# Another order of the work inside a step of a two-cell recurrence: VectorE's stage sums ahead of the GRU's gate products, the GRU's candidate and update later

## The chip, the cores and the metric

The program runs on one core of a Trainium2 chip. The metric is the device time of one execution in microseconds. Five engines matter here: TensorE (PE for its matmuls, PEld for its weight loads), VectorE (DVE), ScalarE (ACT), GpSimd (POOL) and SyncE (SP). Each works through its own instructions in order, and semaphores tie them together.

## The reference, cut to what matters

The model adds four layers to a stream x of 4 sequences, 512 steps and 512 features. The first two are recurrences over the 512 steps; the last two are attention layers and are not touched. Cut to the recurrences:

```
x = x + L0(cond, cond, x, coupling, bias)              # an oscillator, fourth-order Runge-Kutta
x = x + L1(cond, x, W_ih, W_hh, b_ih, b_hh)            # a GRU

def derivative(q, p, drive):                           # L0, four times in a step
    dq = q - q**3 / 3 - p + drive + tanh(q) @ coupling.T + bias
    dp = EPSILON * (q + ALPHA - BETA * p)
# q_next = clip(q + DT/6 * (dq1 + 2*dq2 + 2*dq3 + dq4)), p_next alike

def cell(h, x):                                        # L1, once in a step
    i_r, i_z, i_n = split(x @ W_ih + b_ih)
    h_r, h_z, h_n = split(h @ W_hh + b_hh)
    r, z = sigmoid(i_r + h_r), sigmoid(i_z + h_z)
    n = tanh(i_n + r * h_n)
    return (1 - z) * n + z * h
```

## The kernel before, in words

`recurrence` runs both cells at once: in one pass of the loop the oscillator does step t and the GRU does step t-17, on what the oscillator put out for that step. Features lie on 128 partitions in K = 4 blocks, so that a state of 4 sequences is a tile of 128 x 16. Steps go in chunks of CH = 8. Chunks 0 and 1 (16 steps) run without the GRU, chunks 2 to 63 (496 steps) with both cells, and the last 16 steps are the GRU alone. Chunks 4 to 63 lie in a loop of 6 passes of 80 steps.

A step of the oscillator has four stages s = 0 to 3, each with one product with `coupling` in float16 parts: `pe_low` (L166, 16 matmuls: low part of the weights by the high part of tanh) and `pe_high` (L188, 16 matmuls: high part of the weights by both parts of tanh). Below, LOW and HIGH are these two blocks with the number of the stage. Around a stage's products: VectorE adds the product up in two halves (`add_up`, L437), ScalarE takes tanh of each half in float16 (L267) and of the whole in float32 (L271) and the square (L275), and VectorE makes the low part of tanh (`tanh_low`, L415), the cubic term (`cube`, L421) and the part of the sum without the product (`without_product`, L429). LOW waits for the float16 tanh, HIGH for `tanh_low`. After stage 3 the state is clipped (L473), which releases the first linear part on GpSimd (L291, then L294) and the square on ScalarE.

The GRU's 96 matmuls with `w_hh` (L199, 48 with the low part of the weights, then 48 with the high part) are dealt out behind HIGH of stages 0, 1 and 2 as the table `GRU_AFTER` says; the block behind stage 0 waits for the parts of the new state h. 18 matmuls of the input product (L211, called GI below) stand behind HIGH 3. The GRU's gates on VectorE are four pieces of a generator, `gru_gates`: the first and second sum (L380, L384), the product r * h_n (L388, M1 below) and the sum with i_n (L391, M2). In between ScalarE takes the sigmoids (L283) and 1 - z (L285). `gru_candidate` is ScalarE's tanh of M2 (L237). `gru_update` has three pieces: (1 - z) * n (L360, ON below), the float16 high part of h with h itself (L364, L365), and the low part of h (L368).

No planner sets the order: each engine does its instructions in the order in which the Python code of `pe_step`, `act_step`, `pool_step` and `dve_step` issues them. The places that the change touches are `pe_gru`, the calls of `gru_candidate` in `act_step`, and the order of calls in `dve_step`, where the pieces of the two generators and the drive for the next step (L442) stand between the oscillator's work.

Of the kernel before, what the change touches and what calls it, by code (L numbers as in the profile page):

```python
# [7 lines left out]
ACT, ALU, AX = mybir.ActivationFunctionType, mybir.AluOpType, mybir.AxisListType  # L8

B, T, D, P = 4, 512, 512, 128  # L10
K = D // P
# [5 lines left out]
G3 = 3 * K  # L17
WSCALE = 256.0
# [54 lines left out]
def recurrence(nc, ctx, sems, phase_block, XT, q0, coupling, bias0, w_ih, w_hh, b_ih, b_hh, hn_bias, x, later):  # L73
# [13 lines left out]
    WH = [sb(f"w_hh_{n}", [P, K, 3 * D], F16) for n in ("hi", "lo")]  # L87
    stage_w = sb("stage_w", [P, K, 3 * D])
    biasq = sb("biasq", [P, S])
# [47 lines left out]
    def at(t):  # L137


        return XT[:, ds((t + 1) * S, S)]  # L140
# [14 lines left out]

    gru_list = [(m, k, w) for w in (1, 0) for m in range(G3) for k in range(K)]
    gi_list = [(m, w, x, k) for m in range(G3) for w, x in ((0, 0), (0, 1), (1, 0)) for k in range(K)]
    GRU_AFTER = (32, 36, 28, 0)
    GI_STEP = len(gi_list) // CH

    def pe_low(z, s):
        c, prev = sets[z], sets[1 - z]
# [30 lines left out]
    def pe_gru(z, lo, hi):  # L193
        c = sets[z]
        if lo == 0:
            nc.tensor.wait_ge(c["hx_ready"], 1)
        for n in range(lo, hi):
            m, k, w = gru_list[n]
            r = nc.tensor.matmul(PG[:, m * 8:m * 8 + 8], WH[w][:, k, m * P:(m + 1) * P], HX[:, k, :],  # L199
                                 start=(n == 0), stop=(n == len(gru_list) - 1), skip_group_check=True)  # L200
        if hi == len(gru_list):
            r.then_inc(c["gates_done"], 1)
# [31 lines left out]
    def gru_candidate(z):  # L234

        nc.scalar.wait_ge(sets[1 - z]["m2_ready"], 1)
        nc.scalar.activation(NN[:, :], M2[:, :], ACT.Tanh).then_inc(sets[z]["nn_ready"], 1)  # L237
# [13 lines left out]
    def act_step(z, t, osc, gru, xs=None):  # L251
        c, prev = sets[z], sets[1 - z]
        if isinstance(t, int) and t == T:
            nc.scalar.wait_ge(prev["clipped"], 1)
            nc.scalar.mul(QOUT[:, :], Q[0][z][:, :], 1 / SUM[3]).then_inc(c["out_ready"], 1)
        if gru and not osc:
            gru_candidate(z)
        for s in range(4):
            if osc:
                q = Q[s][z] if s else RAW  # L260
                held = SUM[s - 1]
                for i, (a, b) in enumerate(half):
                    if s == 0:
                        nc.scalar.wait_ge(prev["q_ready"], 7 + i)
                    else:
                        nc.scalar.wait_ge(c["q_ready"], 2 * s - 1 + i)
                    nc.scalar.activation(TX[s % 2][:, a:b, 0:B], kcols(q, a, b).rearrange("p (k b) -> p k b", b=B),  # L267
                                         ACT.Tanh, scale=1 / held).then_inc(c["hi_ready"], 1)
                    if gru and s == 0 and i == 0:
                        gru_candidate(z)  # L270
                nc.scalar.activation(T32[:, :], q[:, :], ACT.Tanh, scale=1 / held).then_inc(c["t32_ready"], 1)  # L271
                if s == 0:

                    nc.scalar.wait_ge(prev["clipped"], 1)
                nc.scalar.activation(SQ[:, :], Q[s][z][:, :], ACT.Square,  # L275
                                     scale=(WSCALE / 3 / held ** 3) ** 0.5).then_inc(c["sq_ready"], 1)
                if s == 0:
                    nc.scalar.mul(QOUT[:, :], Q[0][z][:, :], 1 / held).then_inc(c["out_ready"], 1)
            if xs is not None and s < 3:
                gates_in(z, s, xs)  # L280
            if gru and s == 3:
                nc.scalar.wait_ge(c["s2_ready"], 1)
                nc.scalar.activation(RZ[:, 0:2 * S], S2[:, 0:2 * S], ACT.Sigmoid).then_inc(c["rz_ready"], 1)  # L283
                nc.scalar.wait_ge(c["rz_ready"], 1)
                nc.scalar.activation(OMZ[:, :], RZ[:, S:2 * S], ACT.Copy, scale=-1.0, bias=1.0)  # L285
# [108 lines left out]
    def dve_step(z, t, j, osc, gru, xs=None):  # L394
# [12 lines left out]
        def gru_part(work):  # L407
            if gru:
                next(work)
# [3 lines left out]
        def tanh_low(s):  # L413
            nc.vector.wait_ge(c["t32_ready"], s + 1)
            nc.vector.tensor_tensor(TX[s % 2][:, :, B:2 * B], T32[:, :].rearrange("p (k b) -> p k b", b=B),  # L415
                                    TX[s % 2][:, :, 0:B], ALU.subtract).then_inc(c["lo_ready"], 1)

        def cube(s):
            rate = ((SUM[0] + WSCALE) / SUM[3], WSCALE / SUM[0], WSCALE / SUM[1], (SUM[3] / 3 + WSCALE) / SUM[2])[s]
            nc.vector.wait_ge(c["sq_ready"], s + 1)  # L420
            stt(CUBE[:, :], SQ[:, :], rate, Q[s][z][:, :], ALU.subtract, ALU.mult).then_inc(c["cube_done"], 1)  # L421

        def without_product(s):
            nc.vector.wait_ge(c["cube_done"], s + 1)
            if s == 0:
                nc.vector.wait_ge(prev["lin"], 8)
            else:
                nc.vector.wait_ge(c["lin"], 2 * s)
            nc.vector.tensor_tensor(PRE, LIN[z][:, s, :].rearrange("p (h x) -> p h x", h=2), halves(CUBE),  # L429
                                    ALU.subtract).then_inc(c["pre_ready"], 1)  # L430
# [6 lines left out]
            nc.vector.tensor_reduce(kcols(out, *half[i]), TERMS[i], AX.X, ALU.add).then_inc(c["q_ready"], 1)  # L437

        for s in range(4):
            if s == 0:  # L440

                stt(DRIVE[1 - z][:, :], at(t + 1), WSCALE, biasq[:, :], ALU.mult, ALU.add).then_inc(c["drive_ready"], 1)  # L442
                gru_part(update)
                tanh_low(s)
                gru_part(update)
                cube(s)
                gru_part(update)
                without_product(s)
            elif s < 3:
                tanh_low(s)  # L450
                cube(s)
                without_product(s)
                if s == 2:

                    nc.vector.wait_ge(c["lin"], 4)
                    nc.vector.sem_clear(ranges[1 - z])
            else:

                nc.vector.wait_ge(c["lin"], 6)
                nc.vector.wait_ge(c["q_ready"], 6)  # L460
                stt(PNEW[:, :], Q[3][z][:, :], COEF_P, LIN[z][:, 4, :], ALU.mult, ALU.add).then_inc(c["p_new"], 1)  # L461
                tanh_low(s)
                cube(s)
                gru_part(gates)
                without_product(s)
                gru_part(gates)
                gru_part(gates)
            add_up(s, 0)
            if s == 3:
                gru_part(gates)  # L470
            add_up(s, 1)
        nc.vector.wait_ge(c["q_ready"], 8)
        nc.vector.tensor_scalar(Q[0][1 - z][:, :], RAW[:, :], CLAMP * SUM[3], -CLAMP * SUM[3], ALU.min, ALU.max  # L473
                                ).then_inc(c["clipped"], 1)

    block = phase_block

# [1214 lines left out]
```

## Time and profile before

| | |
|---|---|
| time, median of 3 runs | 6318.1 us (6316.9 to 6326.14) |
| the profiled execution, its own time | 6329.55 us |
| span of its profile, first to last instruction | 6327.6 us |
| TensorE's granted clock, mean of the span | 0.963 |
| matmuls: busy share of the span | 89% (5647.4 us) |
| weight loads | 70% (4441.5 us) |
| VectorE | 61% (3882.0 us) |
| ScalarE | 40% (2549.9 us) |
| GpSimd | 37% (2327.5 us) |

The recurrence takes the first three fifths of the span. Its steps are all alike apart from the first in a chunk and the loop's turns, so that one step, read closely, stands for hundreds. In a row of the timeline the first number is the start in microseconds from the start of the span and the second the duration; then come engine, line, operation, what is written and read, and how many instructions are merged into the row.

### The profile page before, as it was taken

What the parts mean: (1) busy time and instruction counts of PE and PEld (TensorE: products, weight loads), DVE (VectorE), ACT (ScalarE), POOL (GpSimd) and SP (SyncE); (2) the same over time, 40 slices, a digit from 0 to 9 for tenths busy, and PEclk for the clock granted to TensorE, in tenths of its full rate; (3) what the DMA queues carried; (4) which work ended last, traced back from release to release, by engine and by line L of the source; (5) the groups of instructions that cost most, each with busy time, mean ns of one, the idle gap of its engine ahead of it and who ended that gap; (6) DMA issues with size and microseconds to landing.
All of it is one profiled execution on the core that took longest, in us unless ns stands there. A gap on an engine that the chain in (4) does not pass through costs nothing. (4 is left out here: it accounts for less than half of the span.)

```text
span 6327.6 us, 323051 instructions
## 1 busy us (share of the span) xinstructions
PE 5647.4 (89%) x135392; PEld 4441.5 (70%) x135392; DVE 3882.0 (61%) x18227; ACT 2549.9 (40%) x12703; POOL 2327.5 (37%) x7530
## 2 busy tenths in 40 slices
PE   4999999999999999999999985777677999999599
PEld 4999999999998999999999983222243555555244
DVE  5666666666666666666666654555536777777633
ACT  2444444444444444444444432443223555555311
POOL 3455545454554455455544531000002333333300
PEclk9999999999999999999999998888878999999799
DMA  3000000000000000000000000000012444443100
GB/s 116 5 5 5 5 5 5 5 5 6 5 5 5 5 5 5 5 5 5 5 5 5 5 4 16 10 16 20 20 41 54 77 79 86 86 81 66 62 14 13
DMA packets 329857, 154.33 MB, mean 24 GB/s; under 512 B 281136, under 2 KB 318000, under 8 KB 327216
## 3 DMA queue, kind: packets, MB, share of 16 engines
q1 hardware_dynamic: 328368, 133.41, 9.4%
q8 instruction: 1065, 17.45, 1.2%
q14 instruction: 424, 3.47, 0.2%
HBM read 49.46 MB, written 4.19 MB: 8 GB/s over the span
## 5 line engine op out<-in xcount | busy, mean ns | idle before, releaser
L166 PE MATMUL osc<-tanh_parts,coupling_lo 128*128 128x4 f16 x32768 | 1184.0, 166 | 164.5 <-ACT tanh_parts L267 109.4
L188 PE MATMUL osc<-tanh_parts,coupling_hi 128*128 128x8 f16 x32768 | 1178.8, 168 | 35.8 <-issue 4.0
L166 PEld LDWEIGHTS osc<-tanh_parts,coupling_lo 128*128 128x128 f16 x32768 | 1042.3, 104 | 216.1 <-ACT tanh_parts L267 136.5
L267 ACT ACTIVATE tanh_parts<-q 128x8 f16<-128x8 f32 x3072 | 523.3, 206 | 1620.6 <-DVE q L437 1620.2
L188 PEld LDWEIGHTS osc<-tanh_parts,coupling_hi 128*128 128x128 f16 x32768 | 1035.3, 104 | 74.4 <-DVE tanh_parts L415 62.6
L199 PE MATMUL gates<-h_parts,w_hh_lo 128*128 128x8 f16 x24576 | 810.8, 168 | 45.0 <-DVE h_parts L368 35.3
L199 PE MATMUL gates<-h_parts,w_hh_hi 128*128 128x8 f16 x24576 | 807.7, 168 | 13.1 <-issue 11.9
L437 DVE TENSOR_REDUCE q<-osc 128x8 f32<-128x24 f32 x3072 | 476.7, 180 | 554.4 <-PE osc L188 532.9
L199 PEld LDWEIGHTS gates<-h_parts,w_hh_lo 128*128 128x128 f16 x24576 | 735.3, 104 | 48.5 <-DVE h_parts L368 36.8
L199 PEld LDWEIGHTS gates<-h_parts,w_hh_hi 128*128 128x128 f16 x24576 | 738.8, 104 | 17.9 <-issue 17.1
L415 DVE TENSOR_TENSOR tanh_parts<-tanh,tanh_parts 128x16 f16<-128x16 f32 x2048 | 469.6, 229 | 448.4 <-ACT tanh L271 395.6
L291 POOL TENSOR_TENSOR linear_part<-q,coef 128x64 f32<-128x64 f32 (+2 forms) x1536 | 447.7, 291 | 610.7 <-DVE q L437 296.3
L294 POOL TENSOR_TENSOR linear<-linear,linear_part 128x64 f32<-128x64 f32 (+2 forms) x1536 | 446.1, 290 | 120.2
L429 DVE TENSOR_TENSOR osc<-linear,cube 128x16 f32<-128x16 f32 x2048 | 447.7, 219 | 41.7 <-DVE cube L421 2.8
L421 DVE SCALAR_TENSOR_TENSOR cube<-sq,q 128x16 f32<-128x16 f32 x2048 | 431.1, 210 | 0.5
L275 ACT ACTIVATE sq<-q 128x16 f32<-128x16 f32 x2048 | 408.9, 200 | 0.0
L330 POOL TENSOR_SCALAR p_state<-p_new 128x16 f32<-128x16 f32 x512 | 102.7, 201 | 787.4 <-DVE p_new L461 787.4
L271 ACT ACTIVATE tanh<-q 128x16 f32<-128x16 f32 x1536 | 306.6, 200 | 0.0
L283 ACT ACTIVATE rz<-s 128x32 f32<-128x32 f32 x512 | 117.5, 229 | 442.2 <-DVE s L384 442.2
L211 PE MATMUL gi<-x_lo,w_ih_hi 128*128 (+1 forms) x3072 | 264.8, 188 | 3.0 <-issue 2.3
L267 ACT ACTIVATE tanh_parts<-q_raw 128x8 f16<-128x8 f32 x1024 | 204.7, 201 | 142.5 <-DVE q_raw L567 61.0
L1512 DVE TENSOR_REDUCE l_negmax<-l_pa 128x1 f32<-128x512 f32 x256 | 173.7, 691 | 138.3 <-PE l_pa L1364 137.9
(243 smaller groups left out, 10314.5 us busy)
## 6 DMA issues: line engine op xcount, KB each, us to landing
l_w_head<-in_qkv_w SPq DMA_DIRECT2D x48, 256.0 KB, 3.5
l_stage<-in_w SPq DMA_DIRECT2D x8, 1024.0 KB, 5.2
l_q_stack<-l_more_prob SPq DMA_DIRECT2D x192, 32.0 KB, 1.8
l_k_stack<-l_more_prob SPq DMA_DIRECT2D x192, 32.0 KB, 1.9
l_ada_w<-in_ada_w SPq DMA_DIRECT2D x1, 6144.0 KB, 17.3
x_time_major<-in_x SPq DMA_DIRECT2D x1, 4096.0 KB, 12.8
l_w_head<-in_out_w SPq DMA_DIRECT2D x16, 256.0 KB, 4.5
l_probT<-l_prob_parts SPq DMA_TRANSPOSE x256, 3.1
```

What stands on the lines that cost most here:

```text
L166: nc.tensor.matmul(OUT[h][:, 0, col:col + B], C[1][:, k, m * P:(m + 1) * P], TX[s % 2][:, k, 0:B], start=start, stop=False, skip_group_che ...
L188: r = nc.tensor.matmul(OUT[h][:, :, col:col + B], C[0][:, k, m * P:(m + 1) * P], TX[s % 2][:, k, :].rearrange("p (t b) -> p t b", t=2), st ...
L199: r = nc.tensor.matmul(PG[:, m * 8:m * 8 + 8], WH[w][:, k, m * P:(m + 1) * P], HX[:, k, :], start=(n == 0), stop=(n == len(gru_list) - 1), ...
L267: nc.scalar.activation(TX[s % 2][:, a:b, 0:B], kcols(q, a, b).rearrange("p (k b) -> p k b", b=B), ACT.Tanh, scale=1 / held).then_inc(c["hi ...
L271: nc.scalar.activation(T32[:, :], q[:, :], ACT.Tanh, scale=1 / held).then_inc(c["t32_ready"], 1)
L275: nc.scalar.activation(SQ[:, :], Q[s][z][:, :], ACT.Square, scale=(WSCALE / 3 / held ** 3) ** 0.5).then_inc(c["sq_ready"], 1)
L291: nc.gpsimd.tensor_tensor(PART[:, first:5, :], wide(q[:, :]), COEF[n][:, first:5, :], ALU.mult).then_inc(sets[z]["lin"], 1)
L294: nc.gpsimd.tensor_tensor(LIN[z][:, first:5, :], LIN[z][:, first:5, :], PART[:, first:5, :], ALU.add).then_inc(sets[z]["lin"], 1)
L415: nc.vector.tensor_tensor(TX[s % 2][:, :, B:2 * B], T32[:, :].rearrange("p (k b) -> p k b", b=B), TX[s % 2][:, :, 0:B], ALU.subtract).then ...
L421: stt(CUBE[:, :], SQ[:, :], rate, Q[s][z][:, :], ALU.subtract, ALU.mult).then_inc(c["cube_done"], 1)
L429: nc.vector.tensor_tensor(PRE, LIN[z][:, s, :].rearrange("p (h x) -> p h x", h=2), halves(CUBE), ALU.subtract).then_inc(c["pre_ready"], 1)
L437: nc.vector.tensor_reduce(kcols(out, *half[i]), TERMS[i], AX.X, ALU.add).then_inc(c["q_ready"], 1)
```

## The change

The matmuls per step stay the same in number. On TensorE the three GRU blocks have 32 matmuls each (before: 32, 36, 28), the 48 with the low weights read only the high part of h (4 columns instead of 8, so that the product of two low parts is left out), the first block waits for the high part of h, and the wait for the low part stands in the middle of the second block. On VectorE, at the end of stage 3, both stage sums now stand ahead of M1, the clip follows M1, and M2 follows the clip. In stage 0 `tanh_low` and `cube` come first, then ON, `without_product`, the high part of h and h, the first stage sum, the low part of h, and the second stage sum. The drive for the next step moves from the start of stage 0 to stage 2. On ScalarE the candidate moves from between the two float16 tanh of stage 0 to a place behind the square.

VectorE from the end of stage 3 to the clip, in a step of the chunks with both cells. Before (`m` is M1 and then M2, `q_raw` the two stage sums, `q_1` the clip):

```order
L388 TENSOR_TENSOR m<-rz,s 128x16 [waits rz_ready_0]
L437 TENSOR_REDUCE q_raw<-osc 128x8 [waits mm_done_0,pre_ready_0]
L391 TENSOR_TENSOR m<-m,gi 128x16 [waits m1_done_0]
L437 TENSOR_REDUCE q_raw<-osc 128x8 [waits mm_done_0]
L473 TENSOR_SCALAR q_1<-q_raw 128x16 [waits q_ready_0]
```

And now, at the same place:

```order
L441 TENSOR_REDUCE q_raw<-osc 128x8 [waits mm_done_0,pre_ready_0]
L441 TENSOR_REDUCE q_raw<-osc 128x8 [waits mm_done_0]
L392 TENSOR_TENSOR m<-rz,s 128x16 [waits rz_ready_0]
L469 TENSOR_SCALAR q_1<-q_raw 128x16 [waits q_ready_0]
L395 TENSOR_TENSOR m<-m,gi 128x16 [waits m1_done_0]
```

The sums moved ahead of the wait for the sigmoids, and M2 moved behind the clip.

VectorE in stage 0, right behind that. Before (`tanh_parts` is `tanh_low`, `h_parts` first the high and then the low part of h, `osc` is `without_product`):

```order
L442 SCALAR_TENSOR_TENSOR drive<-x_time_major,biasq 128x16
L360 TENSOR_TENSOR on<-one_minus_z,nn 128x16 [waits nn_ready_1]
L415 TENSOR_TENSOR tanh_parts<-tanh,tanh_parts 128x4x4 [waits t32_ready_1]
L364 TENSOR_TENSOR h_parts<-on,zh 128x4x4 [waits on_done_1,zh_done_0]
L365 TENSOR_TENSOR h<-on,zh 128x16
L421 SCALAR_TENSOR_TENSOR cube<-sq,q_1 128x16 [waits sq_ready_1]
L368 TENSOR_TENSOR h_parts<-h,h_parts 128x4x4 [waits h_ready_1]
L429 TENSOR_TENSOR osc<-linear,cube 128x2x8 [waits lin_0,cube_done_1]
L437 TENSOR_REDUCE q<-osc 128x8 [waits mm_done_1,pre_ready_1]
```

And now:

```order
L419 TENSOR_TENSOR tanh_parts<-tanh,tanh_parts 128x4x4 [waits t32_ready_1]
L425 SCALAR_TENSOR_TENSOR cube<-sq,q_1 128x16 [waits sq_ready_1]
L364 TENSOR_TENSOR on<-one_minus_z,nn 128x16 [waits nn_ready_1]
L433 TENSOR_TENSOR osc<-linear,cube 128x2x8 [waits lin_0,cube_done_1]
L368 TENSOR_TENSOR h_parts<-on,zh 128x4x4 [waits on_done_1,zh_done_0]
L369 TENSOR_TENSOR h<-on,zh 128x16
L441 TENSOR_REDUCE q<-osc 128x8 [waits mm_done_1,pre_ready_1]
L372 TENSOR_TENSOR h_parts<-h,h_parts 128x4x4 [waits h_ready_1]
L441 TENSOR_REDUCE q<-osc 128x8 [waits mm_done_1]
```

The drive is gone from here, and the GRU's update stands behind `tanh_low` and `cube`; its low part stands between the two sums.

ScalarE from the sigmoids of stage 3 into stage 0. Before:

```order
L283 ACTIVATE rz<-s 128x32 [waits s2_ready_1]
L285 ACTIVATE one_minus_z<-rz 128x16 [waits rz_ready_1]
L267 ACTIVATE tanh_parts<-q_raw 128x2x4 [waits q_ready_1]
L237 ACTIVATE nn<-m 128x16 [waits m2_ready_1]
L267 ACTIVATE tanh_parts<-q_raw 128x2x4 [waits q_ready_1]
L271 ACTIVATE tanh<-q_raw 128x16
L275 ACTIVATE sq<-q_0 128x16 [waits clipped_1]
```

And now:

```order
L287 ACTIVATE rz<-s 128x32 [waits s2_ready_1]
L289 ACTIVATE one_minus_z<-rz 128x16 [waits rz_ready_1]
L271 ACTIVATE tanh_parts<-q_raw 128x2x4 [waits q_ready_1] x2
L273 ACTIVATE tanh<-q_raw 128x16
L277 ACTIVATE sq<-q_0 128x16 [waits clipped_1]
L241 ACTIVATE nn<-m 128x16 [waits m2_ready_1]
```

The candidate `nn` stood between the two halves of tanh and now follows the square.

The diff:

```diff
@@ -155,8 +155,9 @@
 
     gru_list = [(m, k, w) for w in (1, 0) for m in range(G3) for k in range(K)]
     gi_list = [(m, w, x, k) for m in range(G3) for w, x in ((0, 0), (0, 1), (1, 0)) for k in range(K)]
-    GRU_AFTER = (32, 36, 28, 0)
+    GRU_AFTER = (32, 32, 32, 0)
     GI_STEP = len(gi_list) // CH
+    GRU_LO = G3 * K
 
     def pe_low(z, s):
         c, prev = sets[z], sets[1 - z]
@@ -193,10 +194,13 @@
     def pe_gru(z, lo, hi):
         c = sets[z]
         if lo == 0:
-            nc.tensor.wait_ge(c["hx_ready"], 1)
+            nc.tensor.wait_ge(c["hhi_done"], 1)
         for n in range(lo, hi):
             m, k, w = gru_list[n]
-            r = nc.tensor.matmul(PG[:, m * 8:m * 8 + 8], WH[w][:, k, m * P:(m + 1) * P], HX[:, k, :],
+            if n == GRU_LO:
+                nc.tensor.wait_ge(c["hx_ready"], 1)
+            cols = B if w else 2 * B
+            r = nc.tensor.matmul(PG[:, m * 8:m * 8 + cols], WH[w][:, k, m * P:(m + 1) * P], HX[:, k, 0:cols],
                                  start=(n == 0), stop=(n == len(gru_list) - 1), skip_group_check=True)
         if hi == len(gru_list):
             r.then_inc(c["gates_done"], 1)
@@ -266,8 +270,6 @@
                         nc.scalar.wait_ge(c["q_ready"], 2 * s - 1 + i)
                     nc.scalar.activation(TX[s % 2][:, a:b, 0:B], kcols(q, a, b).rearrange("p (k b) -> p k b", b=B),
                                          ACT.Tanh, scale=1 / held).then_inc(c["hi_ready"], 1)
-                    if gru and s == 0 and i == 0:
-                        gru_candidate(z)
                 nc.scalar.activation(T32[:, :], q[:, :], ACT.Tanh, scale=1 / held).then_inc(c["t32_ready"], 1)
                 if s == 0:
 
@@ -275,6 +277,8 @@
                 nc.scalar.activation(SQ[:, :], Q[s][z][:, :], ACT.Square,
                                      scale=(WSCALE / 3 / held ** 3) ** 0.5).then_inc(c["sq_ready"], 1)
                 if s == 0:
+                    if gru:
+                        gru_candidate(z)
                     nc.scalar.mul(QOUT[:, :], Q[0][z][:, :], 1 / held).then_inc(c["out_ready"], 1)
             if xs is not None and s < 3:
                 gates_in(z, s, xs)
@@ -437,41 +441,34 @@
             nc.vector.tensor_reduce(kcols(out, *half[i]), TERMS[i], AX.X, ALU.add).then_inc(c["q_ready"], 1)
 
         for s in range(4):
-            if s == 0:
-
-                stt(DRIVE[1 - z][:, :], at(t + 1), WSCALE, biasq[:, :], ALU.mult, ALU.add).then_inc(c["drive_ready"], 1)
-                gru_part(update)
-                tanh_low(s)
-                gru_part(update)
-                cube(s)
-                gru_part(update)
-                without_product(s)
-            elif s < 3:
-                tanh_low(s)
-                cube(s)
-                without_product(s)
-                if s == 2:
-
-                    nc.vector.wait_ge(c["lin"], 4)
-                    nc.vector.sem_clear(ranges[1 - z])
-            else:
-
+            if s == 3:
                 nc.vector.wait_ge(c["lin"], 6)
                 nc.vector.wait_ge(c["q_ready"], 6)
                 stt(PNEW[:, :], Q[3][z][:, :], COEF_P, LIN[z][:, 4, :], ALU.mult, ALU.add).then_inc(c["p_new"], 1)
-                tanh_low(s)
-                cube(s)
+            tanh_low(s)
+            cube(s)
+            if s == 0:
+                gru_part(update)
+            if s == 3:
                 gru_part(gates)
-                without_product(s)
-                gru_part(gates)
+            without_product(s)
+            if s == 0:
+                gru_part(update)
+            elif s == 2:
+                nc.vector.wait_ge(c["lin"], 4)
+                nc.vector.sem_clear(ranges[1 - z])
+                stt(DRIVE[1 - z][:, :], at(t + 1), WSCALE, biasq[:, :], ALU.mult, ALU.add).then_inc(c["drive_ready"], 1)
+            elif s == 3:
                 gru_part(gates)
             add_up(s, 0)
-            if s == 3:
-                gru_part(gates)
+            if s == 0:
+                gru_part(update)
             add_up(s, 1)
+        gru_part(gates)
         nc.vector.wait_ge(c["q_ready"], 8)
         nc.vector.tensor_scalar(Q[0][1 - z][:, :], RAW[:, :], CLAMP * SUM[3], -CLAMP * SUM[3], ALU.min, ALU.max
                                 ).then_inc(c["clipped"], 1)
+        gru_part(gates)
 
     block = phase_block
 
```

## Rows read from the trace of the kernel before

**Rows 1.** Busy time by stretch: window, length, engines in turn, clock, DMA share, GB/s.

```profile
1200.00:1800.00 600.00, 576.25 (x20107) 559.69 (x20104) 386.97 (x2579) 260.24 (x1795) 300.73 (x1164) 1.00 0.02 5
```

**Rows 2.** Waits of the weight loads, 200 to 3700 us: total us, times, longest.

```profile
PEld osc L166 <- ACT tanh_parts L267: 108.1, 353, 4.9
PEld osc L188 <- DVE tanh_parts L415: 60.8, 385, 0.3
PEld gates L199 <- issue: 27.5, 60, 2.1
```

**Rows 3.** Timeline of one step with both cells: its blocks of weight loads.

```profile
1284.25 0.50 PEld L188 LDWEIGHTS osc<-tanh_parts,coupling_hi 128*128 128x128 f16 x16
...
1285.47 0.52 PEld L166 LDWEIGHTS osc<-tanh_parts,coupling_lo 128*128 128x128 f16 x16 [0.24 <-ACT tanh_parts L267]
...
1286.14 0.50 PEld L188 LDWEIGHTS osc<-tanh_parts,coupling_hi 128*128 128x128 f16 x16 [0.16 <-DVE tanh_parts L415]
...
1286.62 0.93 PEld L199 LDWEIGHTS gates<-h_parts,w_hh_lo 128*128 128x128 f16 x32
...
1290.89 0.18 PEld L166 LDWEIGHTS osc<-tanh_parts,coupling_lo 128*128 128x128 f16 x4
```

**Rows 4.** The same step's timeline: VectorE and ScalarE between stages 3 and 0, last stage 2.

```profile
1285.12 0.17 DVE L391 TENSOR_TENSOR m<-m,gi 128x16 f32<-128x16 f32 x1
...
1285.21 0.17 DVE L437 TENSOR_REDUCE q_raw<-osc 128x8 f32<-128x24 f32 x1
1285.33 0.22 ACT L237 ACTIVATE nn<-m 128x16 f32<-128x16 f32 x1
1285.42 0.17 DVE L473 TENSOR_SCALAR q<-q_raw 128x16 f32<-128x16 f32 x1
...
1285.78 0.31 DVE L415 TENSOR_TENSOR tanh_parts<-tanh,tanh_parts 128x16 f16<-128x16 f32 x1
...
1286.41 0.16 DVE L368 TENSOR_TENSOR h_parts<-h,h_parts 128x16 f16<-128x16 f32 x1
...
1290.20 0.33 DVE L437 TENSOR_REDUCE q<-osc 128x8 f32<-128x24 f32 x2 [0.56 <-PE osc L188]
```

**Rows 5.** Timeline of the same place in a step without the GRU (chunk 1).

```profile
138.99 0.51 PEld L188 LDWEIGHTS osc<-tanh_parts,coupling_hi 128*128 128x128 f16 x16
...
139.47 0.33 DVE L437 TENSOR_REDUCE q_raw<-osc 128x8 f32<-128x24 f32 x2
...
140.15 0.32 POOL L291 TENSOR_TENSOR linear_part<-q,coef 128x64 f32<-128x64 f32 x1 [0.41 <-DVE q L473]
...
140.18 0.32 DVE L415 TENSOR_TENSOR tanh_parts<-tanh,tanh_parts 128x16 f16<-128x16 f32 x1
140.43 0.16 DVE L421 SCALAR_TENSOR_TENSOR cube<-sq,q 128x16 f32<-128x16 f32 x1
140.55 0.32 POOL L294 TENSOR_TENSOR linear<-linear,linear_part 128x64 f32<-128x64 f32 x1
140.56 0.51 PEld L188 LDWEIGHTS osc<-tanh_parts,coupling_hi 128*128 128x128 f16 x16
...
140.62 0.29 DVE L429 TENSOR_TENSOR osc<-linear,cube 128x16 f32<-128x16 f32 x1
```

**Rows 6.** Timeline of the first step of a chunk: weight loads from HIGH 3.

```profile
1263.05 0.50 PEld L188 LDWEIGHTS osc<-tanh_parts,coupling_hi 128*128 128x128 f16 x16
...
1264.49 0.50 PEld L166 LDWEIGHTS osc<-tanh_parts,coupling_lo 128*128 128x128 f16 x16
...
1265.42 0.48 PEld L199 LDWEIGHTS gates<-h_parts,w_hh_lo 128*128 128x128 f16 x15
```

**Rows 7.** Timeline of a step of the GRU alone: both parts of h.

```profile
3755.26 0.17 DVE L364 TENSOR_TENSOR h_parts<-on,zh 128x16 f16<-128x16 f32 x1
...
3755.56 0.17 DVE L368 TENSOR_TENSOR h_parts<-h,h_parts 128x16 f16<-128x16 f32 x1
```

**Rows 8.** DMA queues, 1000 to 3000 us: packets, MB, share of 16 engines.

```profile
q8 instruction: 532, 8.72, 1.9%
```

## The prediction

> **What bounds the kernel now.** I read the busy times by stretch first. In the loop of the recurrence TensorE has work in 576 of 600 us and VectorE in 387, and the granted clock is 1.00, the upper of its two levels, 2.4 GHz [rows 1]. So the matmuls nearly set the pace, and the next view is what TensorE still waits for: the float16 tanh of ScalarE ahead of LOW, and `tanh_low` of VectorE ahead of HIGH [rows 2].
>
> The timeline of one step says where. From HIGH 3 (1284.25; call this h) to the GRU block behind stage 0 (1286.62, h+2.37) lie 16 + 18 + 16 + 16 = 66 matmuls; from there to LOW 3 (1290.89, 4.27 us later) lie 160, so 26.7 ns each with no wait anywhere in between [rows 3]. At that pace 66 matmuls take 1.76 us. The other 0.61 us of a step are waits, all of them between stages 3 and 0. With LOW 3 (16 matmuls, 0.43) the next HIGH 3 is at 1291.32: a step takes 7.07 us, of which 4.70 run from the GRU block to the next h at TensorE's own pace.
>
> What ends these waits is seen on VectorE. The second sum of stage 3 starts at 1285.21, right behind M2 at 1285.12, which had waited for the sigmoids; the clip follows at 1285.42, `tanh_low` runs from 1285.78 to 1286.09, and HIGH 0 starts 0.05 behind its end [rows 3, 4]. The low part of h ends at 1286.57, and the GRU block starts 0.05 behind that.
>
> **The change, part by part.** The stages 1 to 3 keep their 96 GRU matmuls, so 32, 32, 32 instead of 32, 36, 28 moves LOW 3 by 4 x 26.7 ns = 0.11 against stage 2's sums and nothing in total. Four columns instead of eight save nothing: LOW has four, HIGH eight, and both go at one pace. The only stretch that can change is h to the GRU block, 2.37 us.
>
> The sums go ahead of M1. The trace shows this order already: in the 16 steps without the GRU there are no gate products. There HIGH 3 starts at 138.99 and the sums at 139.47 (h+0.48, both within 0.33), `tanh_low` runs from 140.18 to 140.50 (h+1.19 to h+1.51), and HIGH 0 starts at 140.56, h+1.57 [rows 5]. In the step with the GRU it was h+1.89. The difference, 0.32, is what the two products in the sums' way cost. M1 now stands between second sum and clip, but the clip waits 0.21 for that sum anyway and VectorE starts a ready instruction some 0.09 behind the last (M2, then the sum [rows 4]), so it is hidden; without that cover it would cost its 0.09. M2 falls into the 0.36 between clip and `tanh_low`.
>
> The drive, one VectorE instruction on a tile as large as the clip's (0.17 [rows 4]), goes into stage 2, between the sum without product and the stage sums. VectorE is idle there for 0.56 us until TensorE is done (1290.20 [rows 4]), so I cost it at nothing; if the clearing of semaphores ahead of it took up that idle time, the sums would come up to 0.17 late, and the GRU block behind stage 2, 32 x 26.7 ns = 0.85, would hide that.
>
> The candidate moves behind the square. It starts 0.21 behind M2 and takes 0.22 [rows 4]. The sums end at h+0.81 [rows 5], the clip starts 0.04 behind that and M2 0.09 behind the clip, at h+0.94; so the candidate starts at h+1.15 to h+1.20, the later if the square holds ScalarE, and is through by h+1.42. ON stands behind `cube` (h+1.44 [rows 5]), so at h+1.53, and doesn't wait. Queued behind the candidate on ScalarE are the output's scaling and, in the first step of a chunk, four more; the next tanh is due only behind the sums of stage 0, which start at h+1.57+0.48 = h+2.05.
>
> The GRU block waits for the high part of h instead of the low part, and this is where a new wait comes in, because the high part now stands behind the sum without product. That sum ends at 140.91, h+1.92, held by GpSimd's instruction that started at 140.55 and ended at 140.87 [rows 5]. An instruction behind a held one starts some 0.07 before its end (`cube` at 140.43, `tanh_low` to 140.50); the high part then takes 0.16, and TensorE starts 0.05 later: 1.92 - 0.07 + 0.16 + 0.05 = h+2.06. HIGH 0 is through at 1.57 + 0.43 = h+2.00, so TensorE waits 0.06, and the block starts 0.31 earlier than before. Bounds: with no hold on that sum it would start at h+2.00 (0.37 gained), with ON held as well at h+2.17 (0.20 gained, a rival below). I take 0.31, because the rows of the step without the GRU show the hold at this very place. The low part of h, now between two sums, delays the second by at most 0.09; 0.85 of GRU block cover it. The wait for the low part in the middle of the second block is over by then.
>
> Two exceptions. In the first step of a chunk TensorE computes addresses in GI: HIGH 3 at 1263.05, LOW 0 only at 1264.49, h+1.44 [rows 6]. LOW and HIGH take 0.85, so the GRU block can't start before h+2.29; before it was at 1265.42, h+2.37. Here only 0.08 is gained. And the 16 steps of the GRU alone start their matmuls with the high part, 0.30 ahead of the low part [rows 7].
>
> The sum: of 496 steps with both cells 62 are the first of a chunk. 434 x 0.31 = 134.5; 62 x 0.08 = 5.0; 16 x 0.30 = 4.8; together 144. Against it: TensorE now and then stops for no releaser that the profile shows, 27.5 us in the GRU blocks [rows 2], which are 96 of 242 matmuls. Such stops inside the 66 matmuls of the stretch were partly hidden by the 0.61 of waits and are so less now: at the same rate 27.5 x 66/96 = 19 at most, and I take half, 9.5. That leaves 135. The profiled execution took 6329.55 (its span 6327.6, 1.95 around it), so 6194.5; it lies 11.5 above the median of the runs, and from the median 6318.1 the forecast is **6183 us**.
>
> **A rule of the skill on the place that decides.** `tanh_low` starts at 140.18, 0.03 behind GpSimd's instruction, and ends 0.03 behind the end of that one instead of after its own 0.17 to 0.18 [rows 5]. The Trainium skill, SBUF — State Buffer, section "Who interferes with whom", says that a VectorE instruction with two SBUF inputs and a GpSimd instruction that reads SBUF exclude each other, and that the order of issue decides which one waits. The trace agrees: issued second, `tanh_low` waited. With the order of issue turned round the rule gives the time of the first rival.
>
> **Rivals.** *`tanh_low` first.* GpSimd's instruction is released by the clip and `tanh_low` by ScalarE, and they start 0.03 apart [rows 5]. If M1 delays the clip by more than that, `tanh_low` goes first and takes 0.17, as an instruction that nothing holds, instead of 0.32. HIGH 0 and all behind it come 0.15 earlier: 434 x 0.15 = 65, so 6118. Against it: the clip's own wait is longer than M1 needs. One in ten.
>
> *ON held.* ON is due at h+1.53, 140.52 in the rows of the step without the GRU; GpSimd's next instruction starts at 140.55. If ON comes 0.03 later it ends only behind 140.87, the high part of h waits for it, and the GRU block starts at h+2.17: 434 x 0.11 = 48 less gained, 6231. Two in ten.
>
> *TensorE's instructions don't arrive in time.* This one ends on the other side. 532 packets brought 8.72 MB in 2000 us, one of 16 KB in 3.76 us, some 1.9 in a step [rows 8]. In 600 us TensorE starts 20107 matmuls and 20104 loads [rows 1], 134,000 instructions in 2000 us, so that these bytes are 65 for each: this is TensorE's own stream, and a packet holds some 126 matmuls with their loads, 3.4 us of work without a wait. If the waits between stages 3 and 0 were what lets the packets keep up, each would now stop TensorE for as long as a stop of now, 27.5 / 60 = 0.46 [rows 2]: 1.9 x 0.46 = 0.87 a step against 0.31 gained, 496 x 0.56 = 278, so about 6596. It decides from 0.31 / 1.9 = 0.16 a packet. Against it: the packets keep their queue busy for 1.9% of 16 engines, 608 us or 1.14 us each, a third of 3.4, and the 60 stops are few beside some 930 packets in that time. One in twenty. The Trainium skill, Runtime: NRT & Kernel Launch, section "Instruction fetch mechanics", says that a 16 KiB block is fetched while the one before it runs, and that the crossing is mostly hidden.
>
> *Given back.* A wait in stage 1 could take up what stage 0 gains: 6318. But from HIGH 0 to HIGH 1 TensorE has 0.43 + 0.06 + 0.85 + 0.43 = 1.77 to go, and the same path of sums, tanh and `tanh_low` from HIGH 3 to HIGH 0 took 1.57 with the hold in it [rows 5]; with 0.09 for the second sum 1.66. Three in a hundred.
>
> **How the numbers follow.** Forecast 0.62, `tanh_low` first 0.10, ON held 0.20, instructions late 0.05, given back 0.03. The likeliest alone lies between 6150 and 6205 (stops hidden or not, the GRU block at h+2.00 to h+2.10). The range takes in the first two rivals and some room: 6110 to 6245. A difference under 0.2% (12.6 us) can't be told from none. Faster 0.92, the same 0.03, slower 0.05.
>
> **What would show it.** In the profile after: a step of 6.76 us in the loop and about 7.0 in the first of a chunk; HIGH 0 at h+1.57; `tanh_low` 0.32 long there and ending with GpSimd's instruction; the GRU block released by the high part of h at h+2.06; no idle time ahead of LOW 1 to LOW 3. Wrong if HIGH 0 stays at h+1.89, if the GRU block waits past h+2.2, or if stops without a releaser grow past 0.1 us a step.

## The result: 0.85% faster, less than half of what was forecast

The changed kernel takes 6268.3 us (median of 4 runs, 6257.3 to 6278.0), the kernel before 6322.1 in the same comparison (4 runs, 6316.9 to 6326.4): a ratio of 0.9915, interval 0.9894 to 0.9936. It is faster, by 54 us between the medians, but 85 us short of the forecast and outside the range. The profiled execution took 6262.7 (span 6260.6) where that of before took 6329.55, so 67 us were gained there and 135 were forecast.

The reordering itself did what the prediction said. The first fence is the timeline of a step after the change in a stretch without stops: start, length, engine, line, operation, and in brackets what ended an idle time.

```profile
1724.43 0.50 PEld L189 LDWEIGHTS osc<-tanh_parts,coupling_hi 128*128 128x128 f16 x16
...
1725.16 0.17 DVE L392 TENSOR_TENSOR m<-rz,s 128x16 f32<-128x16 f32 x1
...
1725.28 0.17 DVE L469 TENSOR_SCALAR q<-q_raw 128x16 f32<-128x16 f32 x1
...
1725.60 0.32 POOL L295 TENSOR_TENSOR linear_part<-q,coef 128x64 f32<-128x64 f32 x1 [0.35 <-DVE q L469]
...
1725.62 0.33 DVE L419 TENSOR_TENSOR tanh_parts<-tanh,tanh_parts 128x16 f16<-128x16 f32 x1
...
1725.96 0.16 DVE L364 TENSOR_TENSOR on<-one_minus_z,nn 128x16 f32<-128x16 f32 x1
1726.00 0.32 POOL L298 TENSOR_TENSOR linear<-linear,linear_part 128x64 f32<-128x64 f32 x1
1726.01 0.50 PEld L189 LDWEIGHTS osc<-tanh_parts,coupling_hi 128*128 128x128 f16 x16
...
1726.27 0.16 DVE L368 TENSOR_TENSOR h_parts<-on,zh 128x16 f16<-128x16 f32 x1
...
1726.49 0.93 PEld L203 LDWEIGHTS gates<-h_parts,w_hh_lo 128*128 128x128 f16 x32
...
1731.18 0.50 PEld L189 LDWEIGHTS osc<-tanh_parts,coupling_hi 128*128 128x128 f16 x16
```

With h = 1724.43, HIGH 0 stands at h+1.58 (forecast h+1.57; it was h+1.89 in [rows 3]), the GRU block at h+2.06 (forecast the same; it was h+2.37), and the next h 6.75 later (forecast 6.76; it was 7.07).

What was not forecast stands in the waits of the weight loads (200 to 3640 us; the columns are those of [rows 2]):

```profile
PEld gates L203 <- issue: 45.8, 113, 2.1
PEld osc L167 <- issue: 44.7, 82, 4.8
PEld osc L189 <- issue: 22.0, 65, 0.5
PEld gi L215 <- issue: 11.2, 38, 0.5
PEld osc L167 <- ACT tanh_parts L271: 8.8, 17, 4.4
...
PEld osc L189 <- DVE tanh_parts L419: 2.3, 14, 0.2
```

The two large waits of [rows 2] have gone from 108.1 and 60.8 to 8.8 and 2.3. Stops that nothing in the profile releases ("issue") now make up most of the list: 298 of them, 123.7 us. Before, the same four places had 131, 49.3 us in the same window: 27.3 in the GRU blocks (27.5 to 3700 us, [rows 2]) and

```profile
PEld osc L166 <- issue: 8.8, 29, 0.5
PEld gi L211 <- issue: 7.1, 21, 0.5
PEld osc L188 <- issue: 6.1, 22, 0.5
```

Some 19 us of the increase are only named otherwise: four of five stops of up to 4.9 us at the ends of the loop's body, which were put down to ScalarE before. Without them the changed kernel has 105 us of stops.

The busy times of the same 600 us as in [rows 1], and the instruction packets of the same 2000 us as in [rows 8]:

```profile
1200.00:1800.00 600.00, 582.99 (x20590) 571.90 (x20588) 391.07 (x2637) 266.92 (x1821) 305.59 (x1190) 1.00 0.02 5
```

```profile
q8 instruction: 541, 8.86, 1.9%
```

TensorE is busy 97% of the stretch (96% before), at the upper clock in both kernels. By matmuls it advances 2.4% faster (20590 against 20107), where 7.07 to 6.75 would be 4.7%. Neither line looks like an engine short of instructions.

### The profile page after: what moved, and what is told of

It reads as the page before. It is cut to its first block and busy times, and to the rows that moved or that the text cites. A ratio compares the mean times of both kernels' runs of the same rounds, so it can differ in the third digit from the quotient of the medians.

```text
span 6260.6 us, 323057 instructions
## 1 busy us (share of the span) xinstructions
PE 5609.3 (90%) x135392; PEld 4434.7 (71%) x135392; DVE 3852.2 (62%) x18227; ACT 2567.4 (41%) x12703; POOL 2318.0 (37%) x7530
## 3 DMA queue, kind: packets, MB, share of 16 engines
q14 instruction: 424, 3.47, 0.2%
## 5 line engine op out<-in xcount | busy, mean ns | idle before, releaser
L271 ACT ACTIVATE tanh_parts<-q 128x8 f16<-128x8 f32 x3072 | 559.7, 208 | 1551.3 <-DVE q L441 1546.9
L203 PE MATMUL gates<-h_parts,w_hh_lo 128*128 128x4 f16 x24576 | 812.0, 166 | 47.5 <-DVE h_parts L368 31.8
L419 DVE TENSOR_TENSOR tanh_parts<-tanh,tanh_parts 128x16 f16<-128x16 f32 x2048 | 448.0, 219 | 509.9 <-ACT tanh L273 418.3
L441 DVE TENSOR_REDUCE q<-osc 128x8 f32<-128x24 f32 x3072 | 516.6, 181 | 394.8 <-PE osc L189 357.7
L425 DVE SCALAR_TENSOR_TENSOR cube<-sq,q 128x16 f32<-128x16 f32 x2048 | 370.0, 181 | 0.5
L441 DVE TENSOR_REDUCE q_raw<-osc 128x8 f32<-128x24 f32 x1024 | 167.5, 183 | 129.9 <-PE osc L189 126.0
```

The source lines that it names most:

```text
L203: r = nc.tensor.matmul(PG[:, m * 8:m * 8 + cols], WH[w][:, k, m * P:(m + 1) * P], HX[:, k, 0:cols], start=(n == 0), stop=(n == len(gru_lis ...
```

## Where the stops lie

The weight loads of a stretch of 8 us with stops, in the changed kernel:

```profile
713.84 0.27 PEld L203 LDWEIGHTS gates<-h_parts,w_hh_lo 128*128 128x128 f16 x7 [0.24 <-issue]
...
717.23 0.10 PEld L215 LDWEIGHTS gi<-x_hi,w_ih_lo 128*128 128x128 f16 x1
717.58 0.16 PEld L215 LDWEIGHTS gi<-x_hi,w_ih_lo 128*128 128x128 f16 x3 [0.25 <-issue]
...
720.81 0.26 PEld L203 LDWEIGHTS gates<-h_parts,w_hh_hi 128*128 128x128 f16 x7
721.33 0.32 PEld L203 LDWEIGHTS gates<-h_parts,w_hh_hi 128*128 128x128 f16 x9 [0.25 <-issue]
```

The stops cut blocks in two at places where no instruction waits for a semaphore. They are 3.74 and 3.75 us apart, and between two of them lie 128 weight loads with their matmuls: from 713.84 to 717.58 these are 7 + 16 + 16 + 16 + 32 + 16 + 16 + 4 + 4 + 1. That is 256 instructions, and at 65 bytes each about one packet of 16 KB, the size that q8 brings. Over the whole loop it is mostly so: from 300 to 3400 us, of 316 distances from one stop to the next (stops under 0.9 us), 235 are an exact multiple of 128 weight loads. At 26.7 ns, 128 matmuls are 3.41 us of work.

So there were two theories. **F**: packets come at best one in some 3.7 us, so 242 matmuls can't take under 242 / 128 x 3.72 = 7.03 us a step, whatever order they have; where a step waits longer for something else, the stops vanish into that wait. (3.72 is what the changed kernel's own mean step comes to, in the table below, so this kernel can't test the figure; the other runs can.) **S**: a stop costs its 0.25 us at every packet, whatever the pace, and the changed kernel has more of them for another reason.

## The experiments

**The reordering where fewer instructions are needed.** The product that makes `gi` gets 6 matmuls in a step instead of 18, in both kernels (the edit is the same but for its place), which leaves 230 in a step.

```diff
-    gi_list = [(m, w, x, k) for m in range(G3) for w, x in ((0, 0), (0, 1), (1, 0)) for k in range(K)]
+    gi_list = [(m, w, x, k) for m in range(G3) for w, x in ((0, 0),) for k in range(K)]
...
-                                 start=(w == x == k == 0), stop=(w == 1 and k == K - 1))
+                                 start=(w == x == k == 0), stop=(k == K - 1))
```

In the changed kernel:

> The changed kernel with 6 GI matmuls in a step instead of 18: the two products with a low part are left out of the input product. The dependences stay as they are, since LOW 0 waits for tanh and not for GI; a step without stops should stay at 6.75 us. Theory F: TensorE's instructions come in packets of 256 (128 matmuls with their loads), one packet in about 3.7 us at best, so that a step of 242 matmuls takes 242/128 x 3.7 = 7.0 us whatever the waits. With 230 matmuls the floor is 6.65, under 6.75; the mean step falls from 7.03 to about 6.8 and the time to 6165 (6145 to 6195). Theory S: each packet costs TensorE the same chance of a stop whatever the pace (0.28 us a step by 1.89 packets = 0.15 each); 1.80 packets give 0.27, the mean step 7.02, the time 6255 to 6265.

Measured: 6155.2 us (6151.5 to 6156.3), a ratio of 0.9715 to the kernel before (0.9699 to 0.9731). In the kernel before:

> The kernel before with the same cut of GI (6 matmuls instead of 18, the products with a low part left out). Without stops a step stays at 7.07, since GI lies inside a wait. Theory F: at 230 matmuls a packet has to come only every 3.9 us, the stops (0.10 us a step) nearly vanish, time 6270 to 6295. Theory S: 5% fewer stops, time 6312 to 6320.

Measured: 6298.0 us (6290.7 to 6299.2), 0.9939 (0.9923 to 0.9956), 3 over F's range and far under that of S. The time of before was 6331.3 there, 13 above the one that the expectations went by. Waits of the weight loads, 200 to 3600 us, first with the new order, then with the old one:

```profile
PEld osc L167 <- ACT tanh_parts L271: 157.4, 427, 4.8
...
PEld osc L167 <- issue: 9.4, 23, 1.4
PEld gates L203 <- issue: 9.2, 27, 0.7
PEld osc L189 <- issue: 4.8, 18, 0.5
PEld gi L215 <- issue: 3.3, 11, 0.5
```

```profile
PEld osc L166 <- ACT tanh_parts L267: 276.3, 469, 4.9
...
PEld osc L166 <- issue: 4.9, 9, 0.9
PEld osc L188 <- issue: 2.3, 9, 0.3
...
```

Twelve matmuls less a step gave the old order 33 us and the new one 113 by the medians, some 126 by the ratios, although an undisturbed step of the new order stays at 6.75. With them the stops of the new order fell from 105 us to 26.7, both without the loop's ends, which are put down to ScalarE here. Between the two lie 142.8 us: this is what the reordering is worth where the instructions keep up, against 144 in the forecast's sum. The first steps of a chunk gain more here (their means are 7.21 and 6.89: 0.32 instead of 0.08), so the same sum would be 159; the stops, 26.7 against 10.8 in all four places, take 16 of it.

**One wait put back.** In the changed kernel the first GRU block waits for the low part of h again, with everything else as changed.

```diff
         if lo == 0:
-            nc.tensor.wait_ge(c["hhi_done"], 1)
+            nc.tensor.wait_ge(c["hx_ready"], 1)
         for n in range(lo, hi):
             m, k, w = gru_list[n]
-            if n == GRU_LO:
-                nc.tensor.wait_ge(c["hx_ready"], 1)
```

> The changed kernel, but the first GRU block waits for the low part of h, as before the change, instead of the high part. The low part now stands behind the first stage sum (h+2.05), so it starts near h+2.16, ends near h+2.32, and the GRU block starts at h+2.37: by the dependences a step has 7.06 us again. Theory F: the waits leave the packets time, stops fall back to 0.10 us a step, time 6305 to 6325, some 45 above the changed kernel. Theory S: stops stay at 0.28, the step becomes 7.34, time 6390 to 6410.

Measured: 6337.8 us (6330.1 to 6350.2), 1.001 (1.000 to 1.002), a little over F's range and far under that of S. Its waits, 200 to 3600 us:

```profile
PEld gates L201 <- DVE h_parts L370: 146.9, 467, 0.7
...
PEld gates L201 <- issue: 12.5, 24, 1.8
PEld osc L167 <- issue: 6.6, 23, 0.5
PEld gi L213 <- issue: 4.2, 17, 0.5
PEld osc L189 <- issue: 2.1, 8, 0.3
```

Here TensorE has all its matmuls and loads; one wait ends later, and the one in the middle of the second block, which had nothing left to wait for, is gone. The stops fell from 105 us to 25.4, again without the loop's ends. They go where another wait stands in for them. The run also shows that the change needs this part: with the low part of h where the change puts it, between the two sums, the rest of the new order gains nothing as long as the GRU block waits for it.

**TensorE alone.** 8192 matmuls of 4 columns, then 8192 of 72 and 8192 of 96, each with its own weights, no other engine at work; the output is zeros.

```
for cols in (4, 72, 96):
    for n in range(COUNT):
        r = nc.tensor.matmul(ACC[n // 16 % 2][:, 0:cols], W[:, n % 16, :], X[:, 0:cols],
                             start=(n % 16 == 0), stop=(n % 16 == 15))
```

> The disputed cost by itself: nothing but three series of 8192 matmuls with their weight loads on TensorE, with 4, 72 and 96 columns, no waits between them, all other engines idle, outputs zero. Theory F: the series with 4 columns runs at 28 to 30 ns a matmul (3.6 to 3.85 us a packet, 230 to 246 us), with stops at every 128th matmul; with 72 columns (30 ns, 246 us) there are few stops and with 96 (40 ns, 328 us) none. Theory S: 4 columns run at 26.7 + 1.2 = 27.9 ns, 72 and 96 columns 1.2 ns above their own pace as well (31.2 and 41.2 ns).

Measured, one run, 872.8 us. Busy times in a stretch with 4 and in one with 72 columns (window, length, PE, PEld, VectorE, GpSimd, clock, DMA share, GB/s):

```profile
20.00:220.00 200.00, 187.08 (x6776) 184.36 (x6774) 0.00 (x0) 0.00 (x0) 1.00 0.02 4
250.00:500.00 250.00, 250.00 (x7699) 250.00 (x7696) 0.00 (x0) 0.00 (x0) 1.00 0.02 4
```

The weight loads of 4 columns in the timeline, and the instruction packets of the whole run:

```profile
42.97 3.49 PEld L48 LDWEIGHTS acc<-xs,w 128*128 128x128 f16 x128 [0.51 <-issue]
46.70 3.49 PEld L48 LDWEIGHTS acc<-xs,w 128*128 128x128 f16 x128 [0.23 <-issue]
50.70 3.49 PEld L48 LDWEIGHTS acc<-xs,w 128*128 128x128 f16 x128 [0.51 <-issue]
```

```profile
q8 instruction: 192, 3.15, 1.6%
```

The stops are there with no other engine and no data transfer beside them, always a multiple of 128 loads apart, and the starts here lie 3.73 and 4.00 us apart. Over the stretch it is 200 / 6774 = 29.5 ns a matmul, or 3.78 us for 128. With 72 columns it is 250 / 7696 = 32.5 ns, 4.16 us for 128, with TensorE busy in every microsecond of it; with 96 columns it is 42.5 ns (7532 loads in 320 us), again without a stop. Both theories had these two paces too low (30 and 40 ns by F, 31.2 and 41.2 by S). But where no stop is seen at the borders from one packet to the next, there is no fixed price at each packet, as S has it: what is held is the time that packets take on the average. It is an average only. 48 of the 64 packet borders in the series of 4 columns have a stop, and five packets in a row went through at 17.35 / 5 = 3.47 us each:

```profile
209.49 17.35 PEld L48 LDWEIGHTS acc<-xs,w 128*128 128x128 f16 x640 [0.23 <-issue]
```

A packet's transfer takes 0.016 x 16 x 871.0 / 192 = 1.16 us.

**Less waiting at the same number of instructions.** GpSimd's first product is made to start behind `tanh_low`, so that it can't hold it, in the changed kernel and in that with 6 matmuls for `gi`.

```diff
             nc.gpsimd.wait_ge(prev["clipped"], 1)
+            nc.gpsimd.wait_ge(c["lo_ready"], 1)
             pool_add_part(z, 1, Q[0][z], 1)
```

> The changed kernel, with GpSimd's first linear part waiting for tanh_low of stage 0, so that GpSimd no longer stands in front of it on the shared path. By the dependences HIGH 0 should come 0.15 earlier (h+1.42) and the GRU block 0.18 earlier, a step without stops 6.57 instead of 6.75. Theory F (a packet of 256 TensorE instructions every 3.7 us at best): a step of 242 matmuls is held at 7.0 us by the packets, nothing is gained, ratio to the kernel before as for the changed kernel, 0.988 to 0.993. Theory S (stops come at the same rate whatever the pace): 434 x 0.18 = 78 us less, ratio near 0.979.

Measured: 6285.6 us (6279.4 to 6290.5), 0.9927 (0.991 to 0.9944), not told apart from the changed kernel's 0.9915. The waits that matter, 200 to 3650 us:

```profile
PEld gates L203 <- issue: 56.0, 143, 2.1
PEld osc L167 <- issue: 47.7, 123, 4.7
PEld osc L189 <- issue: 32.1, 95, 0.5
...
PEld gi L215 <- issue: 16.5, 50, 0.5
```

The undisturbed step is shorter, 6.65 to 6.70, and the stops have grown to 411 and 152.3 us (148 without the loop's ends, against 105): the gain is given back in full, as F expects. And with fewer instructions:

> The same wait on GpSimd, on top of the cut of GI (6 matmuls in a step instead of 18, the products with a low part left out), which ran at 0.9715 of the kernel before with 6.83 us a step. Theory F: the floor is now 230/128 x 3.72 = 6.68; of the 0.18 that the dependences give, 0.08 to 0.15 can be had: 40 to 75 us less, ratio 0.960 to 0.966. Theory S: all 0.18, 78 us less, ratio 0.959. If GpSimd's hold didn't matter: 0.9715 again.

Measured: 6131.4 us (6127.6 to 6137.4), 0.9689 (0.9672 to 0.9705). Beside 0.9715 (0.9699 to 0.9731) that is a gain of 0.0026 with overlapping intervals, less than F expected, and by itself it settles nothing. Its timeline shows one reason:

```profile
2765.20 0.18 DVE L420 TENSOR_TENSOR tanh_parts<-tanh,tanh_parts 128x16 f16<-128x16 f32 x1
...
2765.42 0.50 PEld L189 LDWEIGHTS osc<-tanh_parts,coupling_hi 128*128 128x128 f16 x16
...
2765.54 0.33 POOL L295 TENSOR_TENSOR linear_part<-q,coef 128x64 f32<-128x64 f32 x1 [0.71 <-DVE tanh_parts L420]
2765.69 0.22 DVE L369 TENSOR_TENSOR h_parts<-on,zh 128x16 f16<-128x16 f32 x1
...
2765.96 0.32 PEld L203 LDWEIGHTS gates<-h_parts,w_hh_lo 128*128 128x128 f16 x9
```

h is 2764.00 here. `tanh_low` takes 0.18 and HIGH 0 stands at h+1.42, as expected, but the delayed product now holds the high part of h (0.22 long), and the GRU block (its row is cut by the end of the window) stands at h+1.96 instead of h+1.88. Besides, 230 matmuls at 3.72 us per 128 are 6.68 us, more than the 6.57 that was expected of a step.

**Fewer instructions in the whole computation.** Chunks of 16 steps instead of 8: a matmul for `gi` has 64 columns instead of 32, and a step needs 9 of them instead of 18.

```diff
-CH = 8
+CH = 16
-PEEL, BODY = 4, 10
+PEEL, BODY = 4, 7
```

> The changed kernel with chunks of 16 steps instead of 8 (loop of 4 passes of 112 steps): the whole computation, with 9 GI matmuls of 64 columns in a step instead of 18 of 32, so 233 matmuls; the price is 16 more steps of the GRU alone. Theory F: floor 233/128 x 3.75 = 6.83, mean step 6.88 instead of 7.03; 480 x 0.15 = 74 less, 16 steps of 4.7 and of 5.87 more against 16 of 7.03, 57 more, two turns of the loop less, 13: together 30 less, ratio 0.984 to 0.989. Theory S: stops 0.27 a step, mean 7.02, the time 40 above the changed kernel, ratio near 0.998.

Measured: 6234.5 us (6233.1 to 6238.0), 0.9851 (0.9835 to 0.9868). This is the whole computation, and faster than both kernels. Waits, 250 to 3500 us:

```profile
...
PEld osc L167 <- issue: 11.9, 37, 0.5
PEld gates L203 <- issue: 11.5, 34, 0.5
PEld osc L189 <- issue: 9.7, 33, 0.5
...
PEld gi L215 <- issue: 1.4, 6, 0.3
```

The stops are down from 105 us to 34.5, both without the loop's ends, and the mean step to 6.88. Not all of the gain is theirs: half as many first steps of a chunk and three long stops at the loop's end instead of five help too, and 16 more steps of each cell alone cost something.

The steps of all runs side by side. A step is counted from one `p_new` to the next, steps with both cells only, without the few of over 9 us at the ends of the loop's body; the tenth percentile stands for a step without stops. The last column is the mean step times 128 over its matmuls.

| kernel | matmuls in a step | tenth percentile, us | mean, us | us per 128 matmuls |
|---|---|---|---|---|
| before | 242 | 7.07 | 7.17 | 3.79 |
| changed | 242 | 6.75 | 7.03 | 3.72 |
| one wait put back | 242 | 7.07 | 7.19 | 3.80 |
| product behind `tanh_low` | 242 | 6.70 | 7.10 | 3.76 |
| 6 for `gi`, old order | 230 | 7.07 | 7.12 | 3.96 |
| 6 for `gi`, new order | 230 | 6.75 | 6.83 | 3.80 |
| 6 for `gi`, product behind `tanh_low` | 230 | 6.65 | 6.78 | 3.77 |
| chunks of 16 | 233 | 6.75 | 6.88 | 3.78 |
| TensorE alone, 4 columns | | | | 3.78 |

No kernel's mean gets under 3.72, though the undisturbed steps of four of them would allow 3.54 to 3.71.

## Why the forecast was half right

**What held.** HIGH 0, the GRU block and the undisturbed step came within 0.01 us. M1 was hidden, `tanh_low` was held and took 0.33, ON went 0.04 ahead of GpSimd's next instruction and took 0.16, the drive cost nothing, and LOW 1 to LOW 3 follow at TensorE's pace. So neither *`tanh_low` first* nor *ON held* came about. In the first steps of a chunk a quarter take 7.00 or less, as forecast (the median is 7.17, with stops). In the steps of the GRU alone, the wait of the matmuls for h fell from 35.3 us to 30.5, the forecast 4.8.

**The step that failed** is the term "against it". The prediction let the stops lie where they were and asked only how many fall into 66 of 242 matmuls: 9.5 us. The runs put it at 75, as follows. By the table, the mean step of before was 0.10 above its undisturbed one, 49 us in 491 steps. That of the changed kernel is 0.28 above, 139 us, of which the longer first steps of a chunk, 62 x 0.25 = 15, were forecast. So the stops and what they delay grew by 139 - 15 - 49 = 75. And 144 - 75 = 69, where 67 were measured in the profiled executions: the sum closes. Of the 75, the list of waits shows 55 as stops (123.7 - 19 - 49.3); that the other 20 are what the stops delay is not shown one by one.

**Why it failed.** The prediction had the right rival, *TensorE's instructions don't arrive in time*, counted its packets rightly, and dropped it on two wrong readings. (That they stop TensorE at the packets' borders is shown; how, is open, see below.) The first held the transfer time of a packet, 1.14 us, against 3.4 us of work. What counts is the time from one packet to the next. [rows 8] had it, 2000 / 532 = 3.76 us, but a kernel draws its packets as fast as it uses them, so that this row alone could not tell a limit from the kernel's own pace; that it is just the pace at which TensorE alone also stops (3.78) took a run to see. The busy share of the queue said nothing of it. The second took 60 stops among 930 packets as a sign of slack. These were the stops in the GRU blocks alone; the same list had 72 more in the other three places, 22.0 us, and the term "against it" scaled the one row where the others could have been read. Above all, the 0.61 us of waits in a step of before was where most packets were made up for: 7.07 us is 242 / 128 x 3.74, so the kernel stood at the limit already, between the 7.03 that the changed kernel came to and the 7.15 that the pace of TensorE alone would give. Of the 0.31 taken out of each step, 0.04 could be had before 7.03. That more than this was gained lies in the mean: before, its steps took 7.17, not 7.07.

The rival's own price, 278 us lost, was wrong as well, and for a reason worth noting: it added 0.46 us for each packet to the shortened step. Its 0.46 also had in it five stops of up to 2.1 us behind the loop's ends. The packets set a floor under the mean step. They brought the shortened step back to the floor and, in the one run that shortened it further, hardly above it (7.10 against 7.03), so the change could lose its gain to them but hardly turn into a loss. The criterion named at the end ("stops without a releaser grow past 0.1 us a step") did tell: 0.11 a step by the list of waits ((123.7 - 19 - 49.3) / 487 steps in 3440 us), 75 / 491 = 0.15 with what they delay.

The Trainium skill, Runtime: NRT & Kernel Launch, section "Instruction fetch mechanics", has the crossing from one block of instructions to the next mostly hidden. The runs differ: with 26.7 ns for a matmul and its load, it shows as 0.23 to 0.51 us at 48 of 64 borders; with 72 columns it is hidden.

**What stays open** is what happens at the border, when a transfer takes 1.16 us of the 3.7 to 4.0. That the next packet is simply still on its way does not fit: beside the three rows of the run with TensorE alone, transfers start near 44.1, 47.9 and 51.9 us, some 1.2 us behind the end of a stop, and at 0.9 to 1.5 us each they are over about a microsecond before the next stop begins. Nor is TensorE always without a reserve: it began that run with 608 loads, over four borders, without a stop. Whether a border costs a fixed time that longer work hides, or the supply has a pace of its own, no run here tells apart. So "a packet in 3.7 us at best" is what the runs show on the average, and not how it comes about.

## What to carry to other kernels

- Where TensorE runs long blocks of small matmuls, count its instructions as well as its columns: in every run here 128 matmuls with their weight loads took 3.72 us or more on the average, and where the waits were cut further with the same number of matmuls, the mean step gained nothing; with fewer and wider matmuls it did.
- A stop without a releaser that comes back a multiple of 128 loads later in the timeline is the sign of this limit here, and a busy share of 97%, or an instruction queue busy for 1.9%, doesn't contradict it.
- When waits are about to be taken out, ask first what else was being made up for in them: compare the interval between packets that the shortened step would need (6.76 / 242 x 128 = 3.58 us here) with the shortest that any run has kept up (3.72), not with the length of a transfer.

## What the runs showed of the hardware that was not expected

- TensorE alone, at the upper of its two clock levels (granted 1.00 in both stretches), takes 29.5 ns for a matmul of 4 columns with its load over a long stretch, against 26.7 within a packet (3.49 us for 128 loads, the last of them 0.10 long).
- A matmul of 72 columns takes only 32.5 ns with its load, 18 times the columns for 10% more time.
- A VectorE instruction that reads two tiles of SBUF and is issued behind one of GpSimd ended just behind it in both places looked at: `tanh_low` at 1725.95 behind 1725.92 (0.33 long instead of 0.17 or 0.18), and, where a wait moved the same GpSimd instruction behind `tanh_low`, the high part of h at 2765.91 behind 2765.87 (0.22 instead of 0.16). Not every VectorE instruction is held so: the first gate sum, which reads the matmuls' output and one such tile, started at 1724.21, behind GpSimd's of 1724.19, and ended at 1724.42, ahead of its end at 1724.54. The Trainium skill, SBUF — State Buffer, section "Who interferes with whom", says that the order of issue decides who waits, and this agrees. Moving GpSimd's instruction only chose another one to be held.
